# The second LayerNorm of a transformer block from fp32 running sums, with the Wb products in half-size units around it

### What is the reference?

```python
xn = layernorm(x)                       # per token, no weights
h  = layernorm(xn) * ln1_w + ln1_b
h  = h @ in_w + in_b                    # in-projection, 16 heads of 128
y  = ssm_heads(h, A, Bm, Cm, Dm)        # a linear recurrence over 2048 tokens per head
xa = xn + y @ out_w + out_b             # out-projection
m  = layernorm(xa, ln2_w, ln2_b)        # the second LayerNorm
m  = gelu(m @ w1 + b1) @ w2 + b2        # hidden size 8192
ffn = sum over 8 experts of combine[:, e] * (xn @ Wa[e] @ Wb[e])   # rank 128, top 2 of 8
out = x + (xa + m) + ffn
```

### Which lines change?

The bias of the out-projection is no longer added by matmuls: VectorE adds it while it evicts the tile. VectorE also keeps two fp32 tiles of 128 x 2048, S1 and S2, the sums over the first 15 feature tiles of x and of x squared (squared by ScalarE). Each is then given to TensorE in two bf16 parts: S1hi, S2hi are the upper halves of the fp32 words, read in place with a step of two, and S1lo, S2lo the remainders. For each segment of 512 tokens, six matmuls with a 128 x 128 tile of ones sum both over partitions and spread the result at once. Mean and reciprocal deviation are worked out per segment on all 128 partitions, by ScalarE (three steps) and VectorE (two steps). Wb now runs in 32 units of 16 matmuls, a unit being half a tile of tokens in a quarter of PSUM; unit 0 stands ahead of the sums, unit 1 between the second and the third segment, and units 2 and 3 wait for the last two segments. The first W1 weights are loaded after the sums, and the first Wb weights have slots of their own. The copy of the in-projection reads PSUM with a step of 8 words and writes runs of 128, where it read in order and wrote with a step of 256 elements.

```diff
-    rowA = bufB.bitcast(F32)[0:1, 12288:14336]
-    rowB = bufB.bitcast(F32)[0:1, 14336:16384]
-    m_bc = pool1[:, 0:2048]
-    rs_bc = pool1[:, 10240:12288]
-    xsq = (m_bc, rs_bc)
+    S1 = pool1[:, 4096:8192].bitcast(F32)
+    S2 = pool1[:, 8192:12288].bitcast(F32)
+    S1hi = bass.AP(pool1, 4096 + 1, [[20480, 128], [2, D]])
+    S2hi = bass.AP(pool1, 8192 + 1, [[20480, 128], [2, D]])
+    sq = (pool1[:, 12288:14336], pool1[:, 14336:16384])
+    S1lo = pool1[:, 16384:18432]
+    S2lo = pool1[:, 0:2048]
+    rs_bc = sq[0]
+    m_bc = pool1[:, 2048:4096]
 
     def wbsl(m):
-        return pool1[:, 2048:3072] if m % 2 == 0 else pool1[:, 6144:7168]
+        return pool1[:, 18432 + (m % 2) * 1024:18432 + (m % 2) * 1024 + 1024]
+
+    def wbps(u):
+        i, c = ((0, 1024), (1, 0), (0, 0), (1, 1024))[u % 4]
+        return pt[i][:, c:c + 1024]
+
+    def stps(g):
+
+        i, c = ((0, 0), (1, 1024))[g % 2]
+        return pt[i][:, c:c + 512], pt[i][:, c + 512:c + 1024]
+
+    def zps(m, c0, n):
+
+        return bass.AP(pt[m % 2], c0, [[2048, 128], [1, n], [KC_C, KC_K]])
+
+    def seg(ap, g):
+        return ap[:, g * SEG:(g + 1) * SEG]
...
         for m in range(NT):
-            if m == 0:
-                e.wait_ge(s["p_z"], NT)
             if m >= 2:
-                e.wait_ge(s["p_e"], m - 1)
+                e.wait_ge(s["p_e"], 2 * (m - 1))
             e.dma_start(out=wbsl(m), in_=d_wb[m].rearrange("p e j -> p (e j)")).then_inc(
                 s[f"wbl{m % 2}"], 16)
 
         def load_w1(j):
             if j == 0:
+                e.wait_ge(s["p_st"], 4)
+            elif j == 1:
                 e.wait_ge(s["v_x2"], NT)
-            elif j == 1:
-                e.wait_ge(s["p_e"], 15)
             else:
                 e.wait_ge(s["p_h"], j - 1)
...
-            for g in range(NSEG):
-                e.matmul(pt[m % 2][:, g * SEG:(g + 1) * SEG], outb_rb[0:1, m * 128:(m + 1) * 128],
-                         ones_b[0:1, 0:SEG], start=True, stop=False)
             for k in range(NT):
                 for g in range(NSEG):
                     i = e.matmul(pt[m % 2][:, g * SEG:(g + 1) * SEG],
                                  insl(m % 2)[:, k * 128:(k + 1) * 128],
-                                 B(k, g * SEG, (g + 1) * SEG), start=False, stop=(k == NT - 1))
+                                 B(k, g * SEG, (g + 1) * SEG), start=(k == 0),
+                                 stop=(k == NT - 1))
             i.then_inc(s["p_z"], 1)
 
...
-        def wb_mms(m):
-            if m >= 2:
-                e.wait_ge(s["v_e"], m - 1)
+        def wb_mms(u):
+            m, half = u // 2, u % 2
+            if u == 0:
+                e.wait_ge(s["ql"], 64)
+                e.wait_ge(s["v_z"], 15)
+            elif u == 1:
+                e.wait_ge(s["v_z15"], 4)
+            elif u == 2:
+                e.wait_ge(s["v_mb"], 3)
+            elif u == 3:
+                e.wait_ge(s["v_mb"], 4)
+            else:
+                e.wait_ge(s["v_e"], u - 3)
             e.wait_ge(s[f"wbl{m % 2}"], 16 * (m // 2 + 1))
             for e_ in range(8):
-                for g in range(NSEG):
-                    i = e.matmul(pt[m % 2][:, g * SEG:(g + 1) * SEG],
-                                 wbsl(m)[:, e_ * 128:(e_ + 1) * 128],
-                                 pool2[:, e_ * D + g * SEG:e_ * D + (g + 1) * SEG],
+                for g in range(2):
+                    c = e_ * D + half * 1024 + g * SEG
+                    i = e.matmul(wbps(u)[:, g * SEG:(g + 1) * SEG],
+                                 wbsl(m)[:, e_ * 128:(e_ + 1) * 128], pool2[:, c:c + SEG],
                                  start=(e_ == 0), stop=(e_ == 7))
             i.then_inc(s["p_e"], 1)
 
-        e.wait_ge(s["ql"], 64)
-        e.wait_ge(s["v_row"], 1)
+        def sums(g):
+            e.wait_ge(s["a_xq"], NT + g)
+            if g >= 2:
+                e.wait_ge(s["v_mb"], g - 1)
+            for n, parts in enumerate(((S1hi, S1lo, A(15, 0, D)), (S2hi, S2lo, sq[1]))):
+                for j, part in enumerate(parts):
+                    i = e.matmul(stps(g)[n], ones_row128[:, :], seg(part, g),
+                                 start=(j == 0), stop=(j == 2))
+            i.then_inc(s["p_st"], 1)
+
         wb_mms(0)
-        e.wait_ge(s["v_row"], 4)
...
-        for m in range(1, NT):
-            if m == 1:
-                e.wait_ge(s["v_bc"], 8)
-            wb_mms(m)
+        e.wait_ge(s["v_lo"], 2)
+        e.wait_ge(s["v_z15"], 4)
+        sums(0)
+        sums(1)
+        wb_mms(1)
+        sums(2)
+        sums(3)
+        for u in range(2, 32):
+            wb_mms(u)
...
-        for m in range(NT):
+        for m in range(15):
             e.wait_ge(s["p_z"], m + 1)
...
+            e.scalar_tensor_tensor(A(m, 0, D), zps(m, 0, KC_C), outb_c[:, m:m + 1], A(m, 0, D),
+                                   ALU.add, ALU.add).then_inc(s["v_z"], 1)
+            e.wait_ge(s["v_z"], m + 1)
+            if m == 0:
+                e.tensor_copy(S1[:, :], A(0, 0, D)).then_inc(s["v_s1"], 1)
+                e.wait_ge(s["a_xq"], 1)
+                e.tensor_copy(S2[:, :], sq[0]).then_inc(s["v_s2"], 1)
+            else:
+                e.wait_ge(s["v_s1"], m)
+                e.tensor_tensor(S1[:, :], S1[:, :], A(m, 0, D), ALU.add).then_inc(s["v_s1"], 1)
+                e.wait_ge(s["a_xq"], m + 1)
+                e.wait_ge(s["v_s2"], m)
+                e.tensor_tensor(S2[:, :], S2[:, :], sq[m % 2], ALU.add).then_inc(s["v_s2"], 1)
+        e.wait_ge(s["v_s1"], 15)
+        e.tensor_tensor(S1lo, S1[:, :], S1hi, ALU.subtract).then_inc(s["v_lo"], 1)
+        e.wait_ge(s["v_s2"], 15)
+        e.tensor_tensor(S2lo, S2[:, :], S2hi, ALU.subtract).then_inc(s["v_lo"], 1)
+        e.wait_ge(s["p_z"], 16)
+        for g in range(4):
+            e.scalar_tensor_tensor(seg(A(15, 0, D), g), zps(15, 64 * g, 64), outb_c[:, 15:16],
+                                   seg(A(15, 0, D), g), ALU.add, ALU.add
+                                   ).then_inc(s["v_z15"], 1)
+        for g in range(4):
+            s1, s2 = stps(g)
+            e.wait_ge(s["a_ms"], g + 1)
+            e.scalar_tensor_tensor(seg(S2, g), s2, 1.0 / D, seg(S1, g), ALU.mult, ALU.subtract
+                                   ).then_inc(s["v_vr"], 1)
+            e.wait_ge(s["a_rs"], g + 1)
+            e.scalar_tensor_tensor(seg(m_bc, g), s1, NINV, seg(rs_bc, g), ALU.mult, ALU.mult
+                                   ).then_inc(s["v_mb"], 1)
+        e.wait_ge(s["v_mb"], 4)
+        e.wait_ge(s["v_z15"], 4)
         for m in range(NT):
             e.tensor_tensor(B(m, 0, D), A(m, 0, D), rs_bc, ALU.mult).then_inc(s["v_x1"], 1)
             e.wait_ge(s["v_x1"], m + 1)
             e.tensor_tensor(B(m, 0, D), B(m, 0, D), m_bc, ALU.add).then_inc(s["v_x2"], 1)
-            e.wait_ge(s["p_e"], m + 1)
-            e.tensor_tensor(A(m, 0, D), pt[m % 2][:, :], A(m, 0, D), ALU.add
-                            ).then_inc(s["v_e"], 1)
+            for half in range(2):
+                u = 2 * m + half
+                part = A(m, half * 1024, half * 1024 + 1024)
+                e.wait_ge(s["p_e"], u + 1)
+                e.tensor_tensor(part, wbps(u), part, ALU.add).then_inc(s["v_e"], 1)
...
                 outap = bass.AP(bufB, m * D + half * 128,
-                                [[NT * D, 128], [1, 128], [KC_C, KC_K]])
-                e.activation(outap, pt[m % 2][:, 0:1024], AF.Identity,
+                                [[NT * D, 128], [KC_C, KC_K], [1, 128]])
+                inap = bass.AP(pt[m % 2], 0, [[2048, 128], [1, KC_K], [KC_K, 128]])
+                e.activation(outap, inap, AF.Identity,
                              bias=ubias_c[:, m:m + 1]).then_inc(s["a_u"], 1)
...
-        for k in range(NT):
...
+        for m in range(15):
+            e.wait_ge(s["v_z"], m + 1)
+            if m >= 2:
+                e.wait_ge(s["v_s2"], m - 1)
+            e.activation(sq[m % 2], A(m, 0, D), AF.Square).then_inc(s["a_xq"], 1)
+        for g in range(4):
+            e.wait_ge(s["v_z15"], g + 1)
+            e.activation(seg(sq[1], g), seg(A(15, 0, D), g), AF.Square).then_inc(s["a_xq"], 1)
+        for g in range(4):
+            e.wait_ge(s["p_st"], g + 1)
+            e.activation(seg(S1, g), stps(g)[0], AF.Square, scale=1.0 / D
+                         ).then_inc(s["a_ms"], 1)
+            e.wait_ge(s["v_vr"], g + 1)
+            e.activation(seg(S2, g), seg(S2, g), AF.Ln, bias=EPS).then_inc(s["a_ln2"], 1)
+            e.wait_ge(s["a_ln2"], g + 1)
+            e.activation(seg(rs_bc, g), seg(S2, g), AF.Exp, scale=-0.5).then_inc(s["a_rs"], 1)
```

More of the change, by code:

```diff
@@ L37 @@
     "qo0", "qo1", "qo2", "qo3", "qo4", "qo5",
-    "g_ones", "g_sel", "g_onescol", "g_ident",
+    "g_ones", "g_sel", "g_ident",
     "v_const", "v_lwf", "v_sum", "v_var", "v_nrm", "v_rt", "v_lg", "v_comb",
     "v_ub", "v_pr", "v_prep", "v_ph2", "v_fin", "v_ph3", "v_ph4", "v_ctmb",
```

(52 more changed lines are left out.)

### Where does the old version spend its time?

One profiled execution on the slowest core, in us unless ns is written; L12 is line 12 of the kernel. 1 busy time (PEld: TensorE's weight loads), 2 busy tenths in 40 slices (PEclk: granted clock), 3 DMA queues, 4 the chain that ended last, 5 costly groups with the idle time before them and its releaser, 6 DMA issues.

```text
span 3004.1 us, 34020 instructions; the slowest of 8 cores (2986.5 to 3004.1 us)
## 1 busy us (share of the span) xinstructions
PE 2742.7 (91%) x13488; PEld 1257.6 (42%) x13488; DVE 722.2 (24%) x1093; ACT 625.6 (21%) x901; POOL 162.1 (5%) x310
## 2 busy tenths in 40 slices
PE   1248897888699989999999999999999999999999
PEld 1124343443244434444444444444444444444444
DVE  3332114556211146003013013013013013022013
ACT  4466565554100042110110110100100100100100
POOL 1000000000000000000000000000000000000000
PEclk9979998999799989999999999999999999999999
DMA  8623342121222102232132131231231231231288
GB/s 173 130 64 63 63 71 44 37 38 22 87 36 36 28 11 39 42 53 32 29 53 32 29 56 29 33 55 26 35 53 25 36 56 22 37 55 21 48 196 303
DMA packets 60682, 172.72 MB, mean 57 GB/s; under 512 B 7792, under 2 KB 12144, under 8 KB 57968
## 3 DMA queue, kind: packets, MB, share of 16 engines
q0 software_dynamic: 42944, 111.73, 23.1%
q1 hardware_dynamic: 17584, 58.81, 6.1%
HBM read 261.26 MB, written 20.97 MB: 94 GB/s over the span
## 4 chain that ended last, share of the span: by engine, by line
PE 87%; DMA 5%; ACT 4%; issue 2%; DVE 2%; SPq 0%; ACTq 0%; DVEq 0%; POOL 0%; POOLq 0%
PE pt_a L789 15%; PE pt_b L789 15%; PE pt_a L807 13%; PE pt_b L807 13%; PE pt_a L720 4%; PE pt_b L720 4%; DMA pool<-x 4%; PE pt_b L598 4%; PE pt_a L598 4%; PE pt_b L701 3%; PE pt_b L836 2%; PE pt_a L836 2%; PE pt_b L752 2%; PE pt_a L752 2%; ACT bufB L1045 1%
## 5 line engine op out<-in xcount | busy, mean ns | idle before, releaser
L789 PE MATMUL pt_a<-bufB,pool 128*128 128x512 bf16 x2048 | 448.9, 380 | 4.0 <-DMA pool<-w_p 4.0
L789 PE MATMUL pt_b<-bufB,pool 128*128 128x512 bf16 x2048 | 447.2, 379 | 0.0
L807 PE MATMUL pt_a<-pool 128*128 128x512 bf16 x1792 | 395.9, 379 | 0.0
L807 PE MATMUL pt_b<-pool 128*128 128x512 bf16 x1792 | 395.9, 379 | 0.0
L1011 DVE TENSOR_TENSOR bufA<-pt_a,bufA 128x2048 bf16<-128x2048 f32 x48 | 110.0, 2292 | 884.5 <-PE pt_a L807 884.5
L789 PEld LDWEIGHTS pt_a<-bufB,pool 128*128 128x128 bf16 x2048 | 201.0, 98 | 246.8 <-issue 6.8
L789 PEld LDWEIGHTS pt_b<-bufB,pool 128*128 128x128 bf16 x2048 | 200.1, 98 | 241.9
L1134 ACT ACTIVATE pool<-pt_a,b_c 128x2048 bf16<-128x2048 f32 x32 | 63.0, 1969 | 1141.1 <-PE pt_a L789 1141.1
L807 PEld LDWEIGHTS pt_a<-pool 128*128 128x128 bf16 x1792 | 175.4, 98 | 211.3
L807 PEld LDWEIGHTS pt_b<-pool 128*128 128x128 bf16 x1792 | 175.3, 98 | 211.5
L1011 DVE TENSOR_TENSOR bufA<-pt_b,bufA 128x2048 bf16<-128x2048 f32 x48 | 110.0, 2292 | 221.5 <-PE pt_b L807 221.5
(11 more groups left out here) (169 smaller groups left out, 2126.9 us busy)
## 6 DMA issues: line engine op xcount, KB each, us to landing
pool<-w_p POOLq DMA_DIRECT2D x64, 512.0 KB, 5.2
pool<-w_p POOLq DMA_DIRECT2D x112, 256.0 KB, 3.6
pool<-in_w_p POOLq DMA_DIRECT2D x48, 512.0 KB, 6.1
pool<-x SPq DMA_DIRECT2D x8, 2048.0 KB, 13.9
bufB<-x SPq DMA_DIRECT2D x32, 512.0 KB, 19.0
out<-bufB SPq DMA_DIRECT2D x32, 512.0 KB, 17.6
pool<-out_w_p POOLq DMA_DIRECT2D x16, 512.0 KB, 5.2
pool<-wa_p POOLq DMA_DIRECT2D x16, 256.0 KB, 5.1
```

The costliest lines, as they stand in the source:

```text
L789: i = e.matmul(pt[mh % 2][:, g * SEG:(g + 1) * SEG], w1sl(mh)[:, k * 128:(k + 1) * 128], B(k, g * SEG, (g + 1) * SEG), start=(k == 0), sto ...
L807: i = e.matmul(pt[m % 2][:, g * SEG:(g + 1) * SEG], w2ring(n)[:, k * 128:(k + 1) * 128], pool2[:, k * D + g * SEG:k * D + (g + 1) * SEG], ...
```

### How long did it take before?

| what | value |
|---|---|
| median of 3 runs | 3009.29 us (3001.11 to 3485.67) |
| the profiled execution's own time | 3005.64 us |
| span of its slowest core | 3004.1 us |
| PE, DVE, ACT busy | 91%, 24%, 21% of the span |
| mean granted TensorE clock of that core | 0.973 |
| L977, VectorE adds an out-projection tile from PSUM (128 x 2048, read with a step) | 2.29 us |
| L988, VectorE, 2048 columns of fp32 on one partition | 2.28 us |
| L1118, ScalarE squares a tile | 1.90 us |
| L998, L1000, VectorE normalizes a tile in bf16, two passes | 1.22 and 1.23 us |
| chain of waits over the whole span | PE 87%, DMA 5%, ACT 4%, issue 2%, DVE 2% |

### What was expected?

TensorE was taken to bound the kernel around the change, except in the second LayerNorm. The gains 48 + 15 + 6 + 7 = 76 us, from 3005 to 3009, gave about 2931 us, with a range of 2915 to 2952.

### What happened to the run time?

The kernel now needs 2.5% less time.

| | before | after |
|---|---|---|
| executions compared | 3001.11, 3003.34, 3009.29 us | 2927.72, 2928.44 us |
| ratio | | 0.9745, 95% interval 0.9713 to 0.9778 |
| the profiled execution's own time | 3005.64 us | 2927.72 us |
| span of its slowest core | 3004.1 us (core 3) | 2926.1 us (core 0) |
| mean span of the 8 cores | 2995.5 us | 2916.2 us |

The median of all four executions after is 2990.21 us, because two of them were disturbed; the ratio leaves such executions out. The forecast was 2931 us.

The account below looks back on a forecast made before the run.

Parts of the forecast that it names:

- The LayerNorm: Second LayerNorm, between out-projection and third Wb group: its cost to TensorE falls from 55.3 us to about 7, gaining about 48.
- The four segments: Second LayerNorm: four chains of three ScalarE and two VectorE steps, repeating every 2.9 us, end some 17 us after the out-projection.
- Running sums hidden beside the out-projection: Out-projection: the sums add two VectorE passes of 2.3 us per tile, below the 13.9 us that TensorE needs.
- The feared fp32 passes at half of the speed: Strongest counter-case: half-speed VectorE fp32 passes, TensorE stalls with fallen clock, and an unimproved copy end near 3010 us.
- Half-size Wb units as filling: Second LayerNorm: three half-size Wb units of 3.45 us and the sums fill most of the segments' 17 us.
- The bias: Out-projection: bias matmuls take 0.96 us in each of 16 tiles, all on the path; removing them gains 15.4 us.
- From Wb to W1: Between last Wb group and W1: early load and smaller units remove the 4.0 us wait and slow first tile, about 6 us.
- The in-projection copy: In-projection: each copy falls from 4.79 to 1.1 us; only two stand on the chain, gaining about 7 us.
- The step that failed: In-projection: the first two copies stand on the chain while the last x tiles are normalized, for about 7 us.
- The four terms: LayerNorm 48, bias 15, Wb to W1 6 and in-projection copy 7 us, summing to a 76 us gain.

### Why was the prediction right, and which of its terms were off?

The kernel went from 3001 to 3009 us down to 2928 us, where 2931 us had been forecast with a range of 2915 to 2952. The main cause is that the second LayerNorm no longer stands between the out-projection and Wb: it cost TensorE 55.3 us of waiting and side work and now costs 8.1.

- **The LayerNorm, forecast 48 us, in the trace 47.2.** From the end of the out-projection to the third Wb tile (32 matmuls each) passed 69.1 us before and 21.9 after, on the slowest core of each; the mean of the cores gained 46.6. Before, these were 30.9 us of column sums, 13.3 of arithmetic on one partition with a Wb tile beside it, 15.0 of broadcasts and 9.9 for a Wb tile worth 6.9. With the sums over all 16 tiles put back on TensorE behind the out-projection, and all Wb units behind them, the stretch grew by 37.0 us; with the running sums kept but the one-partition arithmetic and the broadcasts put back, by 26.2. Both are needed for the full gain. The running sums look the larger part, but up to 6.9 of the 37.0 us is filling that the same edit took away, and no run put the sums back alone. The forecast gave the new LayerNorm 7 us, 5.2 of them for 24 matmuls; it took 8.1, with two waits of 0.64 and 1.86 us for VectorE's last step of a segment. The four segments were forecast to end 17 us after the out-projection; the last ended 17.4 us after it.
- **Running sums hidden beside the out-projection: as forecast.** VectorE's fp32 passes over 2048 columns took 2.28 us, three passes per tile (6.9 us) stayed within TensorE's 13.8 us, and the last pass was over 2.1 us before the last tile. By the Trainium skill, "VectorE: DVE Perf Modes", section "Mode 1× (REGULAR) — the baseline", fp32 works in the mode that gives one result per cycle. The trace agrees in that bf16 passes of the same size took 1.22 us, about half. The feared fp32 passes at half of the speed reckoned with did not come.
- **Half-size Wb units as filling: as forecast.** The forecast let three half-size units (16 matmuls each) and the sums cover most of the chain of segments. With the first two units, one ahead of the sums and one between them, moved behind the sums, the stretch grew by 6.4 us: TensorE stood 3.1 us before the sums and 2.3 us in them, and the granted clock over them was 0.70; over the same stretch of the changed kernel it was 1.00.
- **The bias, forecast 15.4 us, measured 17: a term sized too small.** The forecast took 0.96 us per tile, the duration of the four bias matmuls. The tile itself was 0.11 us longer beside them: 14.88 us with and 13.81 without, 1.07 per tile. With the bias matmuls alone put back the out-projection grew by 16.7 us and the kernel took 2943.1 us.
- **From Wb to W1, forecast 6 us, in the trace 5.8.** 4.0 us of waiting and a first W1 tile of 15.66 us became no wait and 13.98; from the start of the last 32 Wb matmuls to the second W1 tile it is 26.5 us before and 20.7 after. With the W1 load alone put back behind the last LayerNorm pass, TensorE waited 3.05 us and the tile took 15.66. The load's place is the main cause. The 0.9 us that are left of the wait may be the smaller units', which no run tested alone.
- **The in-projection copy, forecast 7 us, measured 5.8: sized too large.** Each copy went from 4.8 to 1.11 us, as forecast. The step that failed counted two copies in full, 3.7 us each, on the path of the last x tiles. With the old copy alone put back the in-projection grew by 5.8 us, not 7.4. On core 0 the first old copy held TensorE up by 2.6 us and the second by 3.4: behind the first fast copy ScalarE waits 0.75 us for VectorE, which the slow copy had covered. The other copies were hidden behind 6.9 us of matmuls each, as forecast.
- **Errors that cancelled.** The four terms come to 47.2 + 17.1 + 5.8 + 5.8 = 75.9 us, where 76 had been forecast, with the bias too small and the copy too large: that the sum fits so closely is in part luck. The cores' mean span fell by 79.3 us between the two profiled executions. By the means of the cores the four terms are 75.1 of it; the in-projection began 3.0 us earlier (x had arrived), the recurrence was 2.1 us shorter beyond its bias matmuls, and late loads on two cores took 0.9 back. Start and recurrence scatter that much in executions of the same code (the start between 146.4 and 152.9 us in eight profiled executions), and the profiled execution before had the longest mean span of all undisturbed ones on record, 2995.5 us against 2984.3 to 2994.9 in eleven others. So these 5 us are not counted as a gain of the change.

### What carries over to other kernels?

A reduction that TensorE makes in one block after a stage can be gathered during the stage by an engine with room, here two fp32 passes of 2.3 us in each 13.8 us tile; what is left for TensorE is one product with a square of ones, which sums and spreads at once. Cut the arithmetic behind it into segments and keep independent matmuls to put between them; where two changes are linked, price them from both ends, since they do not add up: undone alone they cost 37 and 26 us here, alone on top of the old code they gave about 21 and 10, and together 47. For every engine that writes a layout, look at which side of the copy has the step: here the same copy took 4.8 us with the step in the write and 1.1 with it in the read.

The longest single wait of TensorE that is left between the in-projection and the end was there before and is not touched: the first out-projection tile waits for its weights, whose load is issued when the recurrence has finished. From the kernel after (12.21 us before):

```profile
779.68 1.06 POOL L497 DMA_DIRECT2D pool<-out_w_p  x2 [42.80 <-PE pt_a L675]
...
791.56 16.50 PE L728 MATMUL pt_a<-bufB,pool 128*128 128x512 bf16 x64 [12.43 <-DMA pool<-out_w_p]
```

### What did the runs show of the hardware that was not expected?

- The broadcasts before ran at half the TensorE clock, so that the LayerNorm's cost was in part the clock's: 3.0 us in the Wb tile behind them (9.9 us against 6.9), and a part of the 15.0 us of broadcasts that no run separates. Windows of the kernel before, from the sums to the second Wb tile:

```profile
1044.90:1075.80 30.90, 28.57 (x129) 10.01 (x128) 4.57 (x2) 29.03 (x16) 1.06 (x2) 1.00 0.11 18
1075.80:1089.10 13.30, 7.07 (x33) 3.05 (x33) 6.83 (x3) 5.69 (x3) 0.53 (x1) 0.88 0.14 20
1089.10:1104.10 15.00, 13.99 (x16) 4.84 (x16) 5.63 (x9) 0.00 (x0) 0.00 (x0) 0.50 0.00 1
1104.10:1114.00 9.90, 9.85 (x33) 3.90 (x34) 6.91 (x5) 4.19 (x2) 0.00 (x0) 0.71 0.00 0
```

The granted clock is 0.50 (1.2 GHz) through eight broadcasts that the profile calls 14 us of busy TensorE, after 6.25 us of waiting, and 0.71 over the Wb tile that follows. After the change it is 1.00 over the whole of this stretch:

```profile
1015.30:1037.20 21.90, 19.40 (x89) 8.45 (x88) 12.32 (x16) 11.44 (x17) 0.53 (x1) 1.00 0.09 12
```

- ScalarE wrote 1024 bf16 values per partition with a step of 512 bytes in 4.8 us and in runs in 1.11, while reading fp32 from PSUM with a step of 32 bytes showed no cost (512 columns read in order took 0.60). The Trainium skill, "SBUF — State Buffer", section "Door 1: The DMA port swizzle (why `[64,N]` ≈ `[32,N]`)", says that accesses which stay in one 16-byte line of SBUF go at full speed and each new line pays; the slow write agrees with it, though no run here tried other steps. A matmul that read bf16 with a step of 4 bytes (S1hi) took no longer than one without, 0.22 us each at full clock.
- Two cores lost time at the very end that no core lost before: W1 to the end took 1792.4 us on core 0 and 1790.0 on core 5, and 1787.6 to 1788.1 on the others. The chain of waits after shows what held core 0:

```profile
2791.90 8.47 DMA bufB<-x
...
2802.15 33.24 DMA bufB<-x
...
2835.91 1.24 DVE bufB L1032
...
2837.28 4.87 PE pt_b L838 x14
```

A reload of x for the final sum was 33.2 us on its way, where the median was 16.9. Core 0 took 4.7 us longer than the undisturbed cores, but the kernel only 0.8 longer than without core 0 (core 5, itself late, 2925.3 us) and 1.4 longer than without both (core 7, 2924.7). Other runs had such cores too: three with the old copy (up to 1795.3 us), two with the Wb units behind the sums (up to 1795.6) and one with the late W1 load; the other three had none clearly. Why x comes late on some cores was not tried and stays open.
